# One decoder layer on eight cores: scores from rows in place instead of rows scattered through DRAM, with 24 filler products

**Profiler page.** One profiled execution on the slowest core, in us unless ns is written; L12 is line 12 of the kernel. 1 busy time (PEld: TensorE's weight loads), 2 busy tenths in 40 slices (PEclk: granted clock), 3 DMA queues, 4 the chain that ended last, 5 costly groups with the idle time before them and its releaser, 6 DMA issues.

```text
span 120.1 us, 2795 instructions; the slowest of 8 cores (114.3 to 120.1 us)
## 1 busy us (share of the span) xinstructions
PE 87.7 (73%) x1104; PEld 53.1 (44%) x1104; DVE 60.0 (50%) x183; ACT 35.7 (30%) x94; POOL 23.2 (19%) x38
## 2 busy tenths in 40 slices
PE   6819639999829999960049994999999842299920
PEld 2213136464527355640034573756668831176510
DVE  5001454142525398780007475468887867560481
ACT  2202204103111136750024091265766730011110
POOL 8103007553999000000000100000000100300021
PEclk9975695599975599996555599589999995555699
DMA  3989995698989931989759799700000000000001
GB/s 83 220 251 203 160 272 185 65 93 189 121 173 200 278 88 49 175 120 191 143 169 164 104 175 133 222 0 0 5 5 0 5 5 8 8 3 0 0 0 45
DMA packets 8497, 12.94 MB, mean 108 GB/s; under 512 B 1971, under 2 KB 7236, under 8 KB 8079
## 3 DMA queue, kind: packets, MB, share of 16 engines
q1 hardware_dynamic: 7154, 11.48, 48.8%
q10 hardware_dynamic: 1328, 1.25, 5.2%
HBM read 10.04 MB, written 2.69 MB: 106 GB/s over the span
## 4 chain that ended last, share of the span: by engine, by line
PE 47%; DMA 22%; issue 14%; DVE 5%; ACT 4%; SPq 2%; ACTq 2%; POOL 1%; POOLq 1%; DVEq 0%
PE psM L945 18%; DMA consts_sb<-in_consts 13%; DMA scr_q<-qp 6%; PE psA L1012 5%; PE psA L419 5%; PE psB L437 5%; DMA opsq<-scr_q 4%; PE psC L445 4%; PE psB L1026 3%; PE psM L952 2%; PE psC L1035 2%; SPq L456 2%; PE psM L450 2%; ACTq L584 2%; PE psM L959 1%
## 5 line engine op out<-in xcount | busy, mean ns | idle before, releaser
L573 POOL TENSOR_TENSOR rstd<-rstd,nhalf 35x1 f32<-35x1 f32 (+1 forms) x6 | 3.4, 570 | 74.7 <-DVE rstd L750 74.7
L797 DVE TENSOR_REDUCE mx<-psA 96x1 f32<-96x512 f32 x16 | 10.9, 684 | 10.9 <-PE psA L1012 10.7
L945 PE MATMUL psM<-w_kv,ctx_sb 96*128 96x256 f32 x32 | 11.2, 489 | 0.5 <-DMA w_kv<-in_xwkvT 0.5
L383 DVE TENSOR_REDUCE xmx<-psA 128x1 f32<-128x512 f32 x15 | 10.1, 688 | 2.0 <-PE psA L419 1.8
L1012 PE MATMUL psA<-opsk,opsq 107*96 107x512 bf16 x16 | 8.3, 532 | 2.5 <-DMA opsq<-scr_q 2.5
L368 ACT ACTIVATE xprobs<-psB 128x280 f32<-128x280 f32 (+1 forms) x20 | 8.4, 450 | 3.0 <-PE psB L437 2.7
L945 PE MATMUL psM<-ctx_sb,w_kv 96*128 96x512 f32 x16 | 8.9, 709 | 0.0
L445 PE MATMUL psC<-xprobs,vs 128*17 128x35 f32 x128 | 2.3, 199 | 8.7 <-issue 8.7
L945 PEld LDWEIGHTS psM<-w_kv,ctx_sb 96*128 96x128 f32 x32 | 7.3, 242 | 2.4 <-DMA w_kv<-in_xwkvT 0.7
L648 ACT ACTIVATE probs<-psB 128x384 f32<-128x384 f32 x16 | 7.5, 490 | 2.7 <-PE psB L1026 2.5
L759 DVE SCALAR_TENSOR_TENSOR kres<-psA,cols_sb,kp 128x512 f32<-128x512 f32 x2 | 1.5, 750 | 10.0 <-ACT kp L606 10.0
(11 more groups left out here) (139 smaller groups left out, 163.0 us busy)
## 6 DMA issues: line engine op xcount, KB each, us to landing
scr_x<-xp SPq DMA_DIRECT2D x4, 384.0 KB, 12.0
kx<-scr_x SPq DMA_DIRECT2D x2, 768.0 KB, 8.8
kx<-scr_x SPq DMA_DIRECT2D x2, 512.0 KB, 11.7
ctx_sb<-in_ctxT SPq DMA_DIRECT2D x1, 768.0 KB, 10.5
scr_k<-kp SPq DMA_DIRECT2D x2, 384.0 KB, 6.2
opsk<-scr_k SPq DMA_DIRECT2D x2, 384.0 KB, 6.8
xT_sb<-in_xT SPq DMA_DIRECT2D x2, 256.0 KB, 4.4
opsk<-scr_k SPq DMA_DIRECT2D x2, 256.0 KB, 7.3
```

The source lines that it names most:

```text
L383: dve.tensor_reduce(xmx[:, g % 2, half:half + 1], b.bank[e], AX, ALU.max).then_inc(*b.empties(e))
L797: dve.tensor_reduce(mx[:, s, i:i + 1], bank(e)[0:BODY, :], AX, ALU.max).then_inc(*fast.empties(e))
L945: ins = pe.matmul(b_[0:rows, c0:c1], l, r, start=(n == 0), stop=(n == len(pairs) - 1))
```

**Old kernel.**

| | before |
|---|---|
| device time, median of 3 runs (us) | 124.64 (123.73 to 125.34) |
| profiled execution, slowest core, its span (us) | 120.1 |
| spans of the 8 cores (us) | 114.3 to 120.1 |
| busy: PE / DVE / ACT / POOL (us) | 87.7 / 60.0 / 35.7 / 23.2 |
| moved by DMA | 12.94 MB in 8497 packets |
| read from HBM / written | 10.04 MB / 2.69 MB |
| chain of waits: PE / DMA / issue | 47% / 22% / 14% |

**Computes.**

```python
def _L0_attn_ref(x, Wq, bq, Wk, bk, Wv, bv, Wo, bo):
    Q = (x @ Wq + bq).reshape(B, S, H, Hd)
    K = (x @ Wk + bk).reshape(B, S, H, Hd)
    V = (x @ Wv + bv).reshape(B, S, H, Hd)
    scores = jnp.einsum('bqhd,bkhd->bhqk', Q, K) * scale
    scores = scores + _alibi_bias(S, H, x.dtype)[None]
    attn = jax.nn.softmax(scores, axis=-1)
    out = jnp.einsum('bhqk,bkhd->bqhd', attn, V).reshape(B, S, D)
    return out @ Wo + bo
...
    attn = jnp.einsum('bhnd,bhmd->bhnm', q * scale, k)
    attn = jnp.where(pad_mask[:, None, :, None], attn, jnp.float32(-1000000000.0))
    attn = jax.nn.softmax(attn, axis=-1)
    out = jnp.einsum('bhnm,bhmd->bhnd', attn, v)
...
        r = jax.nn.sigmoid(jnp.einsum('btc,dc->btd', xr, W_r))
        k = jnp.einsum('btc,dc->btd', xk, W_k)
        k_act = jnp.square(jax.nn.relu(k))
        out = r * jnp.einsum('btc,dc->btd', k_act, W_v)
...
    x = _layernorm(x + _L0_attn_ref(...), axis=-1)
    x = _layernorm(x + _L0_xattn_ref(x, ctx_768, mask_BxS_bk0, ...), axis=-1)
    x = _layernorm(x + _L0_ffn_ref(x, ...), axis=-1)
```

**Modification.** The kernel is rebuilt around another layout. The splits into bfloat16 parts and the DRAM scratch are gone: q and k stay in float32 on the partitions on which their projections leave them. Four matmuls, one on each quarter of 32 rows, make the scores of four pairs of heads for a unit of 64 queries, and four bfloat16 products add the ALiBi term. DVE takes the negative maximum of a tile of 128 rows by 512 keys, ACT takes the exponential, TensorE transposes the probabilities in four float32 blocks, and ACT or DVE copies them out. Cross-attention goes the same way, with tiles of 128 rows by 1024 keys. Rows outside the tiles go through tiles of their own (E and XE). Each engine has its own order of work. Weights are loaded as whole contiguous rows, and the constants ahead of the exponential's table load. The filler products ahead of the first projection are 24 instead of 8.

```diff
-WARM_UP = 8
...
+WARM_UP = 24
...
+ORDER = {
+    "pe": """
+    k 0 @01; q @23; k 1; A 0 0 @4567; v 0 @2; E @3; tr 0 0 1 @0; tr 0 0 0 @1; A 0 1 @4567; tr 0 0 3 @0; trE @1; v 1
+    @2; tr 0 1 0 @3; tr 0 1 3 @0; tr 0 0 2 @1; tr 0 1 2 @2; CT 0 @0; xk 1 @23; A 1 0 @4567; tr 0 1 1 @1; xk 0 @23; CT
+    1; tr 1 0 1 @1; tr 1 0 3 @4; tr 1 0 2 @5; wo T @0; tr 1 0 0 @1; A 1 1 @6723; CB 0 @0; x1T m @1; tr 1 1 3 @4; tr 1
+    1 1 @5; mean @1; xq m @45; tr 1 1 0 @2; tr 1 1 2 @3; xv 0 @67; X 0 m @4523; XE m @67; CB 1; X 1 m @2345; wo B @0;
+    xv 1 @67; xtr 1 0 0 m @0; xtr 1 1 0 m @2; xtr 0 1 1 m @3; xtr 0 0 0 m @4; xtr 0 0 1 m @0; xtr 0 1 0 m @2; xtr 1 1
+    1 m @3; xtrE m @4; xtr 1 0 1 m @5; CX 0 m @0; CX 1 m; x2T B @1; xT4 m @0; fk B @1; fr B @0; x2T T @1; fv B @2; fk
+    T @3; fr T @0; fv T @1
+""",
...
-        scr_k = nc.dram_tensor("scr_k", [CC, 3, HD, HC, S], BF16).ap()
-        scr_q = nc.dram_tensor("scr_q", [3, CC, HD, HC, TOK], BF16).ap()
-        scr_x = nc.dram_tensor("scr_x", [CC, 3, HD, HC, S2], BF16).ap()
...
-                sp.dma_start(scr_k[c].rearrange("p d h t -> (d h) p t"), kp[:, c, :, :]).then_inc(k_written[c], 16)
...
-            sp.wait_ge(q_split, 1)
-            sp.dma_start(scr_q.rearrange("p c d h t -> (d h) (p c) t"), qp[:, :, :, :].rearrange("r p c t -> r (p c) t")).then_inc(q_written, 16)
-            sp.wait_ge(k_written[0], 16)
-            rows_back(opsk[:, 0:HC, :], scr_k[0], k_rows_in[0])
-            sp.wait_ge(q_written, 16)
-            for g, part in enumerate(Q_PARTS):
-                load(opsq[HD * g:HD * g + HD, :, :].rearrange("d (c h) t -> d c (h t)", c=CC),
-                     scr_q[part].rearrange("c d h t -> d c (h t)"), q_rows_in)
-            sp.wait_ge(k_written[1], 16)
-            rows_back(opsk[:, HC:H, :], scr_k[1], k_rows_in[1])
...
+            load(xT_sb[:, 0, :], xT[:, 0:S], in_x0)
+            load(xT_sb[:, 1, :], xT[:, S:2 * S], in_x1)
+            load(pat_sb[:, :], bconsts, in_pat)
+            load(ctx_hi[:, :], ctxhi, in_ctx)
+            load(ctx_lo[:, :], ctxlo, in_ctx)
+            load(w_o[:, :, :].rearrange("p g n -> p (g n)"), wo, in_wo)
+            load(w_xq[:, :, :].rearrange("p c n -> p (c n)"), wxq, in_wxq)
+            load(w_ffn[:, :, :, :].rearrange("p m c n -> p (m c n)"), wffn, in_ffn)
...
+            load(w_k[:, :, :].rearrange("p c n -> p (c n)"), wk, in_wk)
+            load(w_q[:, :, :].rearrange("p c n -> p (c n)"), wq, in_wq)
+            load(consts_sb[:, :], consts, in_const)
...
+            load(w_v[:, :, :].rearrange("p c n -> p (c n)"), wv, in_wv)
+            load(bv_r[:, :], bv.rearrange("(a n) -> a n", a=1).broadcast_to([P, D]), in_bv)
+            load(w_kvhi[:, :], wkvhi, in_wkv)
+            load(w_kvlo[:, :], wkvlo, in_wkv)
...
+                elif kind == "exp":
+                    u, c, r = a
+                    n = (u * CC + c) * 4 + r
+                    act.wait_ge(*done("max", u, c, r))
+                    act.activation(probs[:, u, c, r, :], bank(("A", u, c), r), ACT.Exp, bias=nmax[:, n:n + 1])\
+                       .then_inc(*up(e))
...
+                    act.wait_ge(*done("tr", u, c, r))
+                    act.activation(pt[:, :, h:h + 2, UNITS[u]:UNITS[u] + UNIT],
+                                   bank(("tr", u, c, r)).rearrange("p (k h t) -> p k h t", k=KB, h=2), ACT.Copy)\
+                       .then_inc(*up(e))
...
+                    dve.wait_ge(*done("A", u, c))
+                    dve.tensor_reduce(nmax[:, n:n + 1], bank(("A", u, c), r), AX, ALU.max, negate=True).then_inc(*up(e))
...
+                    if kind.startswith("rec"):
+                        dve.wait_ge(*done(f"C{t}", CC - 1, *(a if x else ())))
+                        dve.reciprocal(rec[t][:, :, :], got).then_inc(*up(e))
+                    elif kind.startswith("sh"):
+                        dve.wait_ge(*(done("recX", *a) if x else done("rec", t)))
+                        dve.stream_shuffle(sh[t][:, :, :], rec[t][:, :, :], [HD + n % HD for n in range(32)]).then_inc(*up(e))
+                    else:
+                        dve.wait_ge(*(done("shX", *a) if x else done("sh", t)))
+                        dve.tensor_tensor(attn[t][:, :, :], got, sh[t][:, :, :], ALU.mult).then_inc(*up(e))
...
+            def turn(b_, n, src, rows):
+
+                for i in range(n):
+                    ins = pe.transpose(b_[:, i * rows:i * rows + rows], src[:, i * P:i * P + P], ident[0:rows, 0:rows])
                 return ins
 
             pe.wait_ge(warm_ready, 1)
             for n in range(WARM_UP):
-                pe.matmul(psB[:, n % 2, :], warm[:, 0:P], warm[:, :], start=True, stop=True)
+                pe.matmul(ps[:, 7, :], warm[:, 0:P], warm[:, :], start=True, stop=True)
...
+                    def term(dc, c):
+                        return pe.matmul(bank(("k", 0), dc), w_k[:, c, dc * P:dc * P + P], xT_sb[:, c, :], start=(c == 0),
+                                         stop=(c == CC - 1))
+
+                    if a[0] == 0:
+                        pe.wait_ge(in_wk, 16)
+                        pe.wait_ge(in_x0, 16)
+                        term(0, 0)
+                        term(1, 0)
+                        pe.wait_ge(in_x1, 16)
+                    term(a[0], 1).then_inc(*up(e))
...
+                    for n in range(2):
+                        pe.matmul(bank(e, n), w_kvhi[:, cols], ctx_hi[:, n * HALF:n * HALF + HALF], start=True, stop=False)
+                    for n in range(2):
+                        ins = pe.matmul(bank(e, n), w_kvlo[LO * n:LO * n + LO, cols], ctx_lo[LO * n:LO * n + LO, :], start=False,
+                                        stop=True)
+                    ins.then_inc(*up(e))
...
+                    u, c = a
+                    pe.wait_ge(*done("kev", c))
+                    pe.wait_ge(*done("qev", c))
+                    pe.wait_ge(in_pat, 16)
+                    for r in range(4):
+                        pe.matmul(bank(e, r), qm[32 * r:32 * r + 32, c, u, :, :].rearrange("p a t -> p (a t)"), kT[32 * r:32 * r + 32, c, :],
+                                  start=True, stop=False)
+                    for r in range(4):
+                        ins = pe.matmul(bank(e, r), pat[32 * r:32 * r + 2 * CC * PARTS, c, :], alibi[32 * r:32 * r + 2 * CC * PARTS, :],
+                                        start=False, stop=True)
+                    ins.then_inc(*up(e))
...
+                    for c in range(CC):
+                        pe.matmul(bank(e)[EW * c:EW * c + EW, :], qE[:, c, :], kT[:, c, :], start=True, stop=False)
+                    for c in range(CC):
+                        ins = pe.matmul(bank(e)[EW * c:EW * c + EW, :], patE[:, c, :], alibi, start=False, stop=True)
+                    ins.then_inc(*up(e))
...
+                    pe.wait_ge(*done("exp", u, c, r))
+                    turn(bank(e), KB, probs[:, u, c, r, :], P).then_inc(*up(e))
...
+                    b_ = bank((kind, 0))
+                    for g in range(2 * c, 2 * c + 2):
+                        for kb in range(KB):
+                            for j in range(QG):
+                                h = QG * g + j
+                                ins = pe.matmul(b_[32 * j:32 * j + 32, g * n:g * n + n], vs[:, kb, h, :],
+                                                pt[:, kb, h, FROM[t]:FROM[t] + n], start=(kb == 0), stop=(kb == KB - 1))
+                    ins.then_inc(*up(e))
...
+                    for half in range(2):
+                        for r in range(4):
+                            p0 = 64 * (r % 2)
+                            ins = pe.matmul(bank(e, r // 2 * 2 + half)[p0:p0 + 64, :], qx[32 * r:32 * r + 32, c, :, :].rearrange("p a t -> p (a t)"),
+                                            kx[32 * r:32 * r + 32, c, half * HALF:half * HALF + HALF], start=True, stop=True)
+                    ins.then_inc(*up(e))
...
+                    pe.wait_ge(*done("xexp", c, rr, k))
+                    turn(bank(e), KB, xprobs[:, c, rr, half * HALF:half * HALF + HALF], P).then_inc(*up(e))
```

More of the change, by code:

```diff
@@ L54 @@
-B_ROWS = {"s": SELF_ROWS, "x": XROWS}
-ROUNDS = (0, NX, BODY - NX)
-CONSTS = {}
+TAIL, BODY = 32, 96
+ROWS = {"T": TAIL + 1, "B": BODY + 1}
+FROM = {"T": 0, "B": TAIL + 1}
+TOK = ROWS["T"] + ROWS["B"]
+NT, NB = ROWS["T"], ROWS["B"]
+NF = {"T": NT, "B": BODY}
+UNIT = 64
+UNITS = (1, 1 + UNIT)
+VW = 32
+QG = 4
+GROUPS = H // QG
+LO = DC - P
+PARTS = 3
+EW = 32
+HALF = S2 // 2
+ROUNDS = (0, 32, 64)
+WARM_UP = 24
+SUMS = 64
+COLS = {}
 at = 0
-for name_, width_ in (("ident", P), ("jneg", HG), ("hasprev", 1)):
-    CONSTS[name_] = (at, at + width_)
+for name_, width_ in (("ident", P), ("bq", CC), ("bk", CC), ("mu_r", CC), ("mu_k", CC), ("pscale", 2), ("by_head", HC),
+                      ("hasprev", 1)):
+    COLS[name_] = (at, at + width_)
@@ L98 @@
[L98 to L111, removed]
@@ L112 @@
-"""
-def plan():
[L117 to L156, removed]
@@ new lines, with rare_orders @@
+""",
```

(205 more changed lines are left out.)

1397 lines of the change are left out of this document (554 added, 843 removed), and 3 rows, old and new, of the table EMPTIED_BY.

**Forecast.** TensorE was taken to set the pace, with DVE and ACT mostly hidden behind it: 14 us to the first scores + 72 TensorE work + 9 waits = 95 us span, plus 4.5 gives 100 us, between 91 and 112 us.

**Outcome.** Change in run time: -23.5%.

| | before | after |
|---|---|---|
| device time, median of 4 runs beside each other (us) | 124.19 (123.45 to 125.34) | 95.18 (94.99 to 95.22) |
| ratio, with its 95% interval | | 0.7648 (0.761 to 0.7685) |
| profiled execution: its time / span of its slowest core (us) | not paired / 120.1 | 95.17 / 93.4 |
| busy: PE / DVE / ACT / POOL (us) | 87.7 / 60.0 / 35.7 / 23.2 | 76.6 / 47.8 / 33.8 / 10.4 |
| mean granted TensorE clock of that core | 0.787 | 0.940 |

What follows compares the result with a forecast made beforehand.

Steps and rivals of the forecast that it cites:

- first score product: Front of the kernel: the first scores start at 13 to 14 us instead of 35 us, about 21 us earlier.
- The hole in the middle: Middle of the kernel: the hole of 8.67 us goes, with the scratch traffic behind it.
- TensorE work: Behind the first score: products, transpositions, context products, ALiBi and feed-forward come to 61 to 84 us, say 72.
- Waits: Behind the first score: perhaps 9 us not hidden behind TensorE, above all in the final layer norm and feed-forward chain.
- Offset: Between span and measured time: 4.5 us more in the measured time.
- The transpositions: New TensorE work: about 110 at 0.15 to 0.3 us each, 17 to 33 us.
- A float32 product of 512 columns: Projections, output projections and scores behind 14 us: 1.1 us per product, about 30 such units, 26 to 33 us.
- The rival: Scores and transpositions: quarters do not overlap (about 13 us self, 6 cross), half-speed transpositions add 10 us: about 127 us.
- The fillers: Front of the kernel: 16 more fillers add 3.3 to 6.5 us, and all are done by 8 to 9 us.

**Why the prediction was right.**

**The main cause.** The prediction said that the first score product would come some 21 us sooner, because the splits of q and k and their way through DRAM go. It came 21.3 us sooner on the slowest core: 13.8 us instead of 35.1. This is the main cause of the fall from 124.2 to 95.2 us. In the old kernel the constants, which q's eviction waited for, landed at 18.6 us, and 16.5 us lay between them and the first score, mostly the trip of q out to DRAM (6.90 us) and back (4.35 us). In the new one they land at 9.1 us and hold nothing, as TensorE is busy from the fillers to the end of the projections, and the first score follows these at once. With one trip of q and k through DRAM put back into the new kernel the first score came 8.9 to 12.3 us later on the eight cores and the time rose from 95.2 to 109.2 us, so this wait lies on the path that sets the end. That shows about half of the 21 us. The rest goes with the splits and with the earlier arrival of w_q and the constants. Why these arrive sooner is not settled: issuing them ahead of two other loads in the old kernel brought the constants 2 us forward, the trip of q ended no sooner, and the time stayed at 124.9 us. Fewer bytes in front of them or contiguous rows are the candidates left, and neither was tried alone.

**The hole in the middle.** The prediction said that the hole of 8.67 us goes together with the scratch traffic. It shrank to 1.88 us. It is a fetch of instructions, not a wait for data: one packet of an instruction queue moves in it, it lies in the middle of a run of short context products, and with 16 filler products fewer at the front it stood 16 products later. With 4 MB of stores that nobody waits for, the hole of the new kernel grew to 6.83 us on the slowest core; with the cross keys' trips taken out of the old kernel, its hole shrank from 8.67 to 0.99 us on one core, and the 85 us behind the first score by 12 us. The hole seems to cost more than its length: the granted clock behind it was 0.57, and 1.00 without the traffic. The prediction had no price for that.

**What the new layout costs.** These two gains are 21.3 and about 12 us, 33 us together, and the span fell by 26.7 us. (The time fell by 29.0 us; the old profile is of an execution quicker than the median.) So the work behind the first score is some 7 us longer in the new kernel than in the old one without the trips of the cross keys: 79.6 us on the slowest core, against 73.0 us on the one core above. Full rows in the score products instead of quarters would have cost another 11.8 us of span.

**The terms of the sum.** The prediction added 14 us to the first score, 72 us of TensorE work, 9 us of waits and 4.5 us between span and measured time. Measured: 13.8, 64.1, 15.5 and 1.8 us, which is 95.2.

- *TensorE work, mis-sized by 8 us.* The transpositions are the term. They were priced at 0.15 to 0.3 us, 17 to 33 us for about 110, from four in the old trace that stood alone and took 0.32 us each from start to end. In a row they overlap: the 96 large ones took 12.7 us, 0.13 us each, and the small ones about 3 us. A float32 product of 512 columns was priced at 1.1 us from rows in which the clock was mixed; at a granted clock of 1.00, which the new kernel held from the first score to 73 us, it took 0.95 us. That saved little, as there were more such products than priced: projections and scores behind the first score come to about 35 us by groups that overlap a little, against 26 to 33.
- *Waits, mis-sized by 6.5 us the other way.* The forecast of 9 us was a guess. The hole of 1.9 us stayed, and in the 20.1 us behind the last context product TensorE was busy for 9.95 us only: the end is the chain of layer norms and feed-forward products that the prediction named, and it alone left TensorE idle for 10 us.
- *Offset, mis-sized by 2.7 us.* The 4.5 us compared one profile with the median of other executions. Within one execution of the new kernel it is 1.8 us (95.17 against 93.4), and in 14 of the old kernel 1.8 to 2.6 us.

The first two misses go against each other, so that the total was nearer than its parts was luck.

**The rival.** The strongest way to a slower kernel was that the row quarters would not overlap, for 19 us more, and that transpositions would cost 10 us more at half speed; with the forecast of 100 us that makes 129 us, where the prediction says 127. The quarters overlap: four products took 1.14 us together, and the same four over full rows 3.67 us. With full rows the kernel took 108.5 us in the median, still faster than before. The 19 us were too high as well: the full rows cost 13.5 us of TensorE time.

**The fillers.** The prediction let 24 fillers end at 8 to 9 us; they ended at 9.4 us, behind the data. With 8 of them k's products start at 6.2 us but run at half the speed at first, and the first score comes 0.8 us sooner. The time was 95.6 to 98.0 us, against 95.0 to 95.2. So the 24 fillers bought at most one or two us, and the gain of 29 us is that of the rebuilt data path.

**What to carry to other kernels.**

A scatter through DRAM costs more than its wait: its traffic also held up TensorE's instruction fetch here (8.67 us, and 0.99 without it), and behind a wait TensorE ran at a lower clock (0.56 and 0.57). Ask of every transfer between two products whether a layout exists that needs none, and set its cost against that of the transpositions it takes (here 0.13 us each, 12.7 us in all, on the engine that sets the pace). Price TensorE work by rows at the clock that the new schedule will hold, not by a mean over stretches at both levels.

**What the runs showed of the hardware.**

A hole named "issue" inside one group of short matmuls, at the same count of instructions from the start (16 fillers fewer moved it 16 matmuls later), is an instruction fetch: 1.7 to 2.4 us by core with idle DMA engines, 6.8 us on the slowest core with 4 MB of stores in flight, 5.0 to 9.2 us by core in the old kernel. With the stores in flight, four cores stood at two places, 254 instructions apart. The Trainium skill, page "Runtime: NRT & Kernel Launch", section "Instruction fetch mechanics", says that instructions arrive in 16 KiB blocks over a DMA queue of the sequencer's own, and that crossing a block's boundary is mostly hidden. The packet of 0.02 MB in the hole agrees with the first. The second holds in most of the new kernel, where 8 such packets moved on the slowest core and only one left TensorE standing for more than 0.4 us; it does not hold in the context products, 256 of which go by with their weight loads in under 3 us of work.

The granted clock and the speed of products disagree at the very front. The profile of the new kernel shows a granted clock of 1.00 from the start, and yet the fillers came 0.43 us apart until about 7.1 us, and 0.2 us apart behind it (nine weight loads in 1.82 us):

```profile
6.72 0.15 PEld L724 LDWEIGHTS ps<-warm 128*128 128x128 bf16 x1 [0.28 <-issue]
7.08 1.82 PEld L724 LDWEIGHTS ps<-warm 128*128 128x128 bf16 x9 [0.22 <-issue]
```

That is the ratio of the two levels, 1.2 and 2.4 GHz. With 8 fillers and a pause behind them the weight loads of k's products came 0.85 us apart until 10.6 us, where with 24 fillers they come 0.43 us apart, and there too the record says 1.00. By the spacing of its products TensorE was at the lower level at the front; the record does not show it.
